# A fused two-layer transformer kernel: per-head loads of a broadcast row, one reordered score product, chores of VectorE and GpSimd at other places

**Trace summary.** One profiled execution on the slowest core, in us unless ns is written; L12 is line 12 of the kernel. 1 busy time (PEld: TensorE's weight loads), 2 busy tenths in 40 slices (PEclk: granted clock), 3 DMA queues, 4 the chain that ended last, 5 costly groups with the idle time before them and its releaser, 6 DMA issues. The chain is left out here.

```text
span 1674.9 us, 12901 instructions
## 1 busy us (share of the span) xinstructions
PE 1097.2 (66%) x3638; PEld 478.0 (29%) x3638; DVE 1299.8 (78%) x2234; ACT 1149.0 (69%) x876; POOL 472.3 (28%) x460
## 2 busy tenths in 40 slices
PE   2245556666657766776676657665218988889897
PEld 1001112222223222222222222223114453454544
DVE  5887779899889899899989977834776868878611
ACT  1499989899999999999999999982103333233221
POOL 3224223214114114212411310101553534524400
PEclk8566676667666766666676667676658989999999
DMA  1678897887889779878897888670000000000000
GB/s 42 163 160 198 176 185 170 187 178 161 184 177 189 159 174 190 182 155 177 181 188 152 189 182 179 138 183 0 0 0 1 0 0 13 0 13 0 1 13 13
DMA packets 107077, 194.96 MB, mean 116 GB/s; under 512 B 74080, under 2 KB 85088, under 8 KB 86496
## 3 DMA queue, kind: packets, MB, share of 16 engines
q0 software_dynamic: 18432, 134.23, 39.2%
q1 hardware_dynamic: 88544, 59.55, 15.3%
HBM read 40.39 MB, written 2.36 MB: 26 GB/s over the span
## 5 line engine op out<-in xcount | busy, mean ns | idle before, releaser
L1348 DVE SCALAR_TENSOR_TENSOR u<-scores,u 128x1024 f32<-128x1024 f32 x256 | 301.2, 1218 | 60.6 <-PE scores L442 58.1
L454 PE MATMUL bc_pv<-w,v_group 128*9 128x512 f32 x1024 | 265.8, 668 | 56.4 <-ACT w L807 56.4
L1329 DVE TENSOR_SCALAR u<-recip_q_bc,recip_k 128x512 f32<-128x512 f32 x512 | 218.5, 489 | 37.1 <-DMA v<-u 31.0
L442 PE MATMUL scores<-op_qk 64*128 64x512 bf16 x512 | 184.2, 479 | 95.0 <-DVE u L1348 84.8
L807 ACT ACTIVATE w<-w,curvature_sb 128x2048 f32<-128x2048 f32 x128 | 245.8, 1991 | 0.4
L801 ACT ACTIVATE w<-v 128x2048 f32<-128x2048 f32 x128 | 234.9, 1899 | 1.2 <-DMA v<-u 0.8
L676 PE MATMUL scores<-u,qk_rows 128*128 128x512 f32 x512 | 221.5, 594 | 0.0
L1069 POOL DMA_DIRECT2D v<-u x128 | 113.1, 902 | 295.0 <-ACT u L782 223.1
L1357 DVE SCALAR_TENSOR_TENSOR v<-u 128x2048 f32<-128x2048 f32 x64 | 155.9, 2440 | 0.0
L785 ACT ACTIVATE v<-v 128x2048 f32<-128x2048 f32 x64 | 120.2, 1900 | 32.2 <-DVE v L1357 32.2
L676 PEld LDWEIGHTS scores<-u,qk_rows 128*128 128x128 f32 x512 | 97.9, 191 | 124.3 <-issue 122.7
(11 more groups left out here) (268 smaller groups left out, 1892.0 us busy)
## 6 DMA issues: line engine op xcount, KB each, us to landing
v<-u POOLq DMA_DIRECT2D x128, 1024.0 KB, 10.4
recip_q_bc<-recip_q_rows SPq DMA_DIRECT2D x32, 1024.0 KB, 5.4
op_qk<-qk_rows SPq DMA_TRANSPOSE x128, 4.7
qk_rows<-in_h SPq DMA_DIRECT2D x2, 1024.0 KB
out_x<-x_res SPq DMA_DIRECT2D x8, 256.0 KB, 2.2
x_in<-in_x SPq DMA_DIRECT2D x24, 64.0 KB, 3.4
qk_rows<-in_w SPq DMA_DIRECT2D x3, 256.0 KB
u<-in_x SPq DMA_DIRECT2D x8, 64.0 KB, 2.1
```

What stands on the lines that cost most here:

```text
L442: ins = nc.tensor.matmul(SC[half][:, c, :], OP[64 * e:64 * e + 64, p, 1, kt * P:(kt + 1) * P], OP[64 * e:64 * e + 64, p, 0, :], start=True ...
L454: ins = nc.tensor.matmul(BCPV[32 * j:32 * j + HD + 1, :], VG[:, kt, j, :], W[:, j, kt * SEQ:(kt + 1) * SEQ], start=(kt == 0), stop=(kt == ...
L1329: ins = nc.vector.tensor_scalar(U[:, j, kt * SEQ:(kt + 1) * SEQ], RAS[:, j, :], rb, 1.0 / EPS, ALU.mult, ALU.min)
L1348: nc.vector.scalar_tensor_tensor(u, SC[half][:].rearrange("p a b -> p (a b)"), 0.0, u, ALU.max, ALU.mult).then_inc(S["u_done"], 1)
```

**Timings so far.**

| what | value |
|---|---|
| median of 3 runs | 1679.31 us (1673.08 to 1681.53) |
| profiled execution, its own time | 1676.69 us |
| span in the trace | 1674.9 us |
| PE busy | 1097.2 us (66%) |
| DVE (VectorE) busy | 1299.8 us (78%) |
| ACT (ScalarE) busy | 1149.0 us (69%) |
| POOL (GpSimd) busy | 472.3 us (28%) |
| queue of GpSimd's DMAs | 39.2% of 16 engines |
| queue of the other DMAs | 15.3% of 16 engines |

**Task.**

```
q, k, v = x@Wq.T + bq, x@Wk.T + bk, x@Wv.T + bv      # by heads
project(y) = y * tanh(c*|y|) / (c*|y| + eps)         # onto the ball, c = sqrt(|curvature|)
q, k, v = project(q) * sigmoid(radial), project(k), project(v)
dist2  = |q|^2 + |k|^2 - 2 q.k
cosh   = max(1 + 2*dist2 / max((1-|q|^2)(1-|k|^2), eps), 1 + eps)
scores = -arccosh(cosh) / (c + eps) / sqrt(8)
attn   = softmax(scores); out = (attn @ v) @ Wo.T + bo + x@Wb.T + bb
x = layernorm(x + out); x = layernorm(x + ffn(x))
```

**Patch.** The load of recip_q_bc is issued by heads, each after the r of that head, where one load waited for all four. In group 3 scores 1 stand ahead of the weighing of heads 0 and 1. The first four operations of project_to_ball become ball_scales and run in group 0, where they ran in group 1. GpSimd's residual sums and two of its squares move behind a wait for an r of the next group; VectorE's sums of those squares move with them. The transposition and the copy of the row of 1/(1-|q|^2) stand a little sooner. The line of names gets rq_loaded_0 to rq_loaded_3 for rq_loaded.

```diff
--- before.py
+++ after.py
...
@@ -358,35 +358,44 @@
                 need(sp, "rq_ev", b + 1, alone=True)
                 sp.dma_start(rq_rows[b].rearrange("h (t q) -> (h t) q", t=QT), RQT[:]).then_inc(S["rq_stored"], 16)
 
-            def load_rq(n):
+            def load_rq(n, j):
 
                 need(sp, "rq_stored", batch_count(n) * 4, alone=True)
-                need(sp, "r_done", 4 * n, alone=True)
-                rows = rq_rows[n // QT][ds((n % QT) * GH, GH), :].rearrange("a q -> (a q)")
-                sp.dma_start(RAS[:].rearrange("p a q -> p (a q)"), rows.partition_broadcast(P)).then_inc(S["rq_loaded"], 16)
+                need(sp, "r_done", 4 * n - 3 + j, alone=True)
+                row = rq_rows[n // QT][(n % QT) * GH + j, :]
+                sp.dma_start(RAS[:, j, :], row.partition_broadcast(P)).then_inc(S[f"rq_loaded_{j}"], 16)
 
             def prologue(sp):
                 store_rq(0)
-                load_rq(0)
+                for j in range(GH):
+                    load_rq(0, j)
                 sp.wait_ge(S["rows_spread"], 1)
                 turn_pair(0, 0)
                 turn_pair(0, 1)
                 turn_pair(1, 0)
-                load_rq(1)
+                for j in range(GH):
+                    load_rq(1, j)
 
             def body(sp, i, has, g, pre, proj):
                 if has(1):
                     turn_pair(i + 1, 1)
                 if proj and g in (0, 2, 3):
                     load_x(i + (8, 0, 7, 7)[g])
-                if g == 2 and pre:
-                    store_rq((i - g) // QT + 1)
+                late = g == 2 and pre
+                if has(2) and not late:
+                    load_rq(i + 2, 0)
                 if has(2):
                     turn_pair(i + 2, 0)
+                if late:
+                    store_rq((i - g) // QT + 1)
+                    load_rq(i + 2, 0)
+                if has(2):
+                    load_rq(i + 2, 1)
+                    load_rq(i + 2, 2)
                 if g == 3 and proj:
                     load_x(i + 8)
                 if has(2):
-                    load_rq(i + 2)
+                    load_rq(i + 2, 3)
 
             segments(sp, prologue, body, lambda sp: None, lambda sp: None)
 
@@ -554,14 +563,16 @@
                     turn_y1(i - 6)
                     ffn_up(i - 6, evacuated)
                     ffn_gate(i - 6)
+                if has(1) and g == 3:
+                    scores(i + 1, 1)
                 if has(-1):
                     weigh(i - 1, 0)
-                if has(1):
+                if has(1) and g != 3:
                     scores(i + 1, 1)
+                if g == 2 and pre:
+                    turn_rq((i - g) // QT + 1, i - 1 if has(-2) else 0)
                 if has(-1):
                     weigh(i - 1, 1)
-                if g == 2 and pre:
-                    turn_rq((i - g) // QT + 1, i - 1 if has(-2) else 0)
                 if g == 3 and proj:
                     turn_x(i + 7, gated)
                 if has(1):
@@ -872,7 +883,7 @@
                 for j in range(GH):
                     if has(0):
                         head_log(i, j)
-                    if j == 2 and g == 2 and pre:
+                    if j == 1 and g == 2 and pre:
                         keep_rq((i - g) // QT + 1)
 
             def last_root(count):
@@ -1105,17 +1116,18 @@
                 b = (i - g) // QT + 1
                 if has(0):
                     add(i, 0)
-                if g > 1 and proj:
-                    square_y(i + 6, g - 2)
                 if g == 0 and has(-1) and has(7):
                     square_y(i + 7, 3)
                 if has(0):
                     add(i, 1)
-                if g > 0 and proj:
-                    residual(i + 7)
                 if has(0):
                     add(i, 2)
                     add(i, 3)
+                if g in (1, 3) and proj:
+                    need(pool, "r_done", 4 * i + 5, alone=True)
+                    residual(i + 7)
+                if g == 3 and proj:
+                    square_y(i + 6, 1)
                 if g == 1 and pre:
                     need(pool, "r_done", 4 * i + 6, alone=True)
                     split_highs(b, i - 2 if has(-4) else None)
@@ -1125,6 +1137,10 @@
                     need(pool, "r_done", 4 * i + 5, alone=True)
                     split_lows(b, 1, True)
                     split_scalars(b)
+                if g == 2 and proj:
+                    need(pool, "r_done", 4 * i + 6, alone=True)
+                    residual(i + 7)
+                    square_y(i + 6, 0)
                 if has(0):
                     gather_v(i, g)
                 if g == 1 and pre:
@@ -1259,7 +1275,7 @@
                 link(nc.vector.tensor_tensor(NR[:, 0, :], NR[:, 0, :], NR[:, 1, :], ALU.add))
                 nc.vector.tensor_scalar(NR[:, 1, :], NR[:, 0, :], HALFC, None, ALU.mult).then_inc(S["sn_ready"], 1)
 
-            def project_to_ball(b, before):
+            def ball_scales(b):
 
                 base = [b * 7]
 
@@ -1277,6 +1293,9 @@
                 q = NR[:, 0, 0:NH * QT].rearrange("p (h t e) -> p h t e", t=QT, e=2)
                 link(nc.vector.tensor_tensor(q, q, RAD2.rearrange("p (h e) -> p h e", e=2).unsqueeze(2).to_broadcast([P, NH // 2, QT, 2]),
                                              ALU.mult))
+
+            def project_to_ball(b, before):
+
                 need(dve, "split_chain", b * 7)
                 nc.vector.tensor_tensor(YH[:].rearrange("p (m d) -> p m d", d=HD),
                                         YP[:, 0:NH, :, :].rearrange("p h t (e d) -> p (h t e) d", d=HD),
@@ -1319,7 +1338,7 @@
             def head_r(n, g, j):
 
                 pair = 2 * g + j // 2
-                dve.wait_ge(S["rq_loaded"], 16 * n + 16)
+                dve.wait_ge(S[f"rq_loaded_{j}"], 16 * n + 16)
                 if j == 0:
                     need(dve, "rb_ready", n - g + QT)
 
@@ -1475,6 +1494,7 @@
 
                 batch_squares(0)
                 norm_newton(0)
+                ball_scales(0)
                 project_to_ball(0, None)
                 square_yhat(0)
                 ball_norms(0)
@@ -1516,9 +1536,13 @@
                     head_u(i + 1, 1)
                 if has(-6):
                     finish_silu(i - 6)
+                if g == 0 and pre:
+                    ball_scales(b)
                 if has(1):
                     front(2)
                     head_u(i + 1, 2)
+                if g > 1 and proj:
+                    sum_squares(i + 6, g - 2)
                 if g == 3 and proj:
                     copy_x_turned(i + 7)
                 if has(-1):
@@ -1550,8 +1574,8 @@
                     head_v(i + 1, 3)
                 if has(-5):
                     stats_a(i - 5)
-                if g > 0 and proj:
-                    sum_squares(last, 3 if g == 3 else g - 1)
+                if g == 3 and proj:
+                    sum_squares(last, 3)
 
             X4 = XR[:, LAST:TILES, :]
 
```

More of the change, by code:

```diff
@@ L230, in emit @@
             ball_chain floored yhat_ready yhsq_ready scal_ready vp_ready rb_ready split_chain qk_ready
-            turned_0 turned_1 rq_ps rq_ev rq_stored rq_loaded score_ps r_done u_done v_done roots_done added_0 added_1 added_2 added_3 ln_done e_done pv_done first_root vg_ready ot_ev o_ps o_ev
+            turned_0 turned_1 rq_ps rq_ev rq_stored rq_loaded_0 rq_loaded_1 rq_loaded_2 rq_loaded_3 score_ps r_done u_done v_done roots_done added_0 added_1 added_2 added_3 ln_done e_done pv_done first_root vg_ready ot_ev o_ps o_ev
             rz_done on_ready ont_ps ont_ev wo_ps ya_done bna_done mva_ready rsta rsta_ready y1_ready y1t_ps y1t_ev
```

**Effect.** Change in run time: +1.3%.

The changed kernel takes 1699.76 us (median of 4 runs, 1697.45 to 1703.0) against 1677.32 us of the kernel before (4 runs): ratio 1.0128, 95% interval 1.0104 to 1.0153, so it is slower by 1.3%, or 22 us. Beside the experiments the kernel before was timed in 13 runs, with a median of 1678.42 us; one of them, at 2058.93 us with a granted clock of 0.54 where the others have 0.73 to 0.74, was a slow one and stays out of the ratios.

The account below looks back on a forecast made before the run. VectorE and ScalarE both bound a first-layer group of about 33 us. Groups 3, 1, 2, 0 sum to 1.0 + 1.8 + 0.6 - 1.8 = 1.6 us a batch, 10 to 11 us over six to seven batches: 1669 us (1656 to 1682).

Parts of the forecast that it names:

- Group 0 pays for the scales: Group 0: the scales' 2.38 us come in behind u 1, about 0.6 us is spare, so 1.8 us are lost.
- Group 1 gains 1.8 us: Group 1: the scales' 2.38 us leave, about 1.2 counting; most of ScalarE's 2.2 us of waits for v goes; 1.8 us gained.
- Group 2 gains 0.6 us: Group 2: v without GpSimd's work beside it gives 0.6 us.
- Group 3 gains 1.0 us: Group 3: scores 1 go into TensorE's gap, u 2 comes about 1 us sooner, most of VectorE's wait moves there.
- The load by heads frees no wait: Loading by heads gains nothing, as VectorE waited for no load of this tile in the window looked at.
- The rival that I had named: Group 0 pays all 2.38 us, group 3 gives nothing, small loads slow v's adds: 1692 us; chance of slower 0.10.

**Why the prediction was wrong.**

I had forecast 1669 us with a range of 1656 to 1682, and 10 to 11 us saved. The change made it 22 us slower, 1699.76 us.

The main cause: the four operations of VectorE that make the ball's scales were moved into group 0, where they hold VectorE back by 2.4 us against ScalarE. The two DMA transposes wait for the last scores, and so for VectorE; the accumulating DMA of head 0 waits for ScalarE's roots. Their distance shrank by this same amount: the pair was issued 3.5 and 2.3 us ahead of the DMA before, and 1.2 us ahead and 0.1 us behind it afterwards. Met like this, both stand still. The DMA landed 12.7 to 19.2 us after its issue in five groups (7.4 us in such a group before), and r 0 of group 1 (VectorE's first r there, written over a u that this DMA reads) waited 29.7 us for it in sum. With the scales back in group 1 and all the rest of the change kept, the kernel took 1655.06 us; with the scales left in group 0 and the meeting taken away, by a wait of GpSimd for the transposes, it took 1675.77 us; with the scales moved alone, and nothing else of the change, it took 1743.13 us. Between these kernels lie three differences: the stall, 1699.76 - 1675.77 = +24.0 us; the scales in group 0 without the stall, 1675.77 - 1655.06 = +20.7 us; all else, 1655.06 - 1678.42 = -23.4 us (1678.42 us is the kernel before beside the experiments). The second isn't the price of the scales alone, as it holds GpSimd's added wait and a change of TensorE's clock. Over five batches of the traces groups 0 took 11.2 us more, groups 3, where the clock was lower, 7.4 us more, and groups 1 and 2 together 3.0 us less. What of it the added wait costs wasn't tested. Of the third, 11.5 us lie in groups 3, where one part of the change is the scores put ahead of the weighings and the clock was higher too (below).

Step by step:

- Group 0 pays for the scales, 1.8 us. The right mechanism and nearly the size: the group went from 31.81 to 33.76 us, and over five batches by 2.2 us each. This is the step that failed, by what it left out. I priced the shift only where ScalarE waits for v, and not what else hangs on VectorE's u: the transposes, and with them the landing of head 0's DMA, 24.0 us.
- Group 1 gains 1.8 us, as the scales leave it and ScalarE waits less for v. It lost 3.6 us a batch by the stall. Without the stall, in the kernel with GpSimd's wait, a group 1 took 32.60 us where it took 33.72, so the gain is 1.1 us and the step too large even so. Most of it isn't the scales': with them back in group 1 and all else of the change kept it took 33.05 us. I had let 1.2 us of the scales' 2.4 count before scores 1 bind; they bind sooner, and u 1, which hardly waited for them before (0.04 us), waits 0.7 to 1.7 us in the kernel with GpSimd's wait.
- Group 2 gains 0.6 us, as v runs without GpSimd beside it. Missed. The v did fall to 2.28 us, but the group took 33.23 us after 32.57: a sum of squares of 0.54 us stands there now ahead of u 3, and u 1 waits 1.24 to 1.47 us for scores in three of five groups, where before it waited 0.60 us in three. Why those scores come later wasn't tested.
- Group 3 gains 1.0 us, since scores 1 go ahead of the weighings and the wait moves to u 2. Over five batches it gained 1.2 us each, but that nearness is luck: no group gained 1 us as I had it. In two groups the wait did move, with 3.36 and 3.85 us at u 2, and the group got no shorter (34.88 and 35.32 us, 34.98 and 35.01 before). In the three later ones TensorE did both weighings in 5.7 to 5.8 us and not 7.6, as its clock was higher, u 2 waited 0 to 1.2 us, and the group took 32.5 to 32.6 us.
- "The load by heads frees no wait", and four small loads might slow the sums. Wrong beside the stall: with one load of 1 MB in their place the kernel took 1737.49 us, 37.7 us more than the changed kernel. The small loads shorten the stall (head 0's DMA landed after 12.7 to 19.2 us with them, after 18.2 to 23.6 with the one load); what they give without a stall wasn't tested.

Group 3's clock is seen in two stretches of the trace after, 436.3 to 452 us and 579 to 595 us (us, busy by engine, then the mean granted share of TensorE's clock, where 1.00 is 2.4 GHz and 0.50 is 1.2 GHz, DMA share, GB/s):

```profile
436.30:452.00 15.70, 13.37 (x52) 4.91 (x53) 11.65 (x23) 11.56 (x9) 2.46 (x4) 0.61 1.11 202
579.00:595.00 16.00, 12.46 (x58) 5.05 (x58) 14.24 (x25) 14.75 (x10) 2.42 (x4) 0.81 1.08 207
```

and in the weighings themselves, in the timelines of these stretches:

```profile
443.78 7.62 PE L463 MATMUL bc_pv<-w,v_group 128*9 128x512 f32 x32
...
585.63 5.76 PE L463 MATMUL bc_pv<-w,v_group 128*9 128x512 f32 x32
```

In the trace before, the same stretch of group 3 had 0.73, and the two weighings took 5.17 and 3.61 us, 8.8 in sum:

```profile
566.00:582.00 16.00, 13.76 (x53) 5.07 (x54) 11.01 (x23) 14.44 (x10) 1.26 (x2) 0.73 1.04 194
...
571.58 5.17 PE L454 MATMUL bc_pv<-w,v_group 128*9 128x512 f32 x16
```

So this step took the weighings as they stood in one trace, while their length depends on the clock: those of heads 0 and 1 took 5.17 us there at a mean granted clock of 0.69, and in the trace after 5.06 us at 0.54 in one group and 3.18 us at 1.00 in another. The reordering came with a change of the clock as well. It also moves between kernels: with GpSimd's wait added, three of five groups 3 had weighings of 7.5 to 7.6 us and took 34.8 to 35.3 us, while with the scales back in group 1 all five had the clock at 1.00 in their weighings, of 6.0 us, and took 32.5 us. Why the clock rises sooner in some wasn't tested.

The rival that I had named (small loads slow the sums, 1692 us) had the right place, the landing of the accumulating DMA, and the wrong cause: with the small loads kept and the scales back in group 1, head 0's DMA landed within 7.6 us in every group 1, and the kernel took 1655.06 us.

**What to carry to other kernels.**

When a chore moves on one engine, list all that waits for that engine's later work, the DMAs too, and compare the issue times of transfers that two engines release: a shift of 2.4 us on VectorE cost 24.0 us more through transfers that met in five batches, twice the shift each time. Where a transfer lands late, look at the bytes moved in that stretch; 17 GB/s with 1 MB outstanding was a stall here and not a full queue, and a later issue landed earlier. A part of a change that is priced at nearly nothing may be worth timing alone: here one part hid a gain of 1.35% of the others.

**What the runs showed of the hardware.**

A DMA transpose and an accumulating DMA from GpSimd's queue can block each other when they start together. An 8 KB packet of the accumulating DMA takes 0.63 us in the traces and took up to 12.2 us then; transposes that land 5 us after their issue (3.4 us with no 1 MB load ahead of them) took up to 18.4 us in the changed kernel, and up to 38.9 us in the kernel with the scales moved alone. For the two issued at 494.86 and 496.1 us in the trace after, the profile has:

```profile
DMA to landing us min/median/max: 8.6/12.9/17.3
```

It is no matter of overlap alone: in the kernel before, transposes issued 3.5 and 2.3 us ahead of the DMA at 625.54 us landed 1.9 and 2.4 us after its issue, and nothing stalled. It depends on tenths of a microsecond. Counted from the issue of head 0's DMA, pairs issued at -1.3 and -0.1 us or later, up to +0.1 and +1.4 us, stalled; one at -1.5 and -0.3 us didn't. One pair at +0.1 and +1.5 us, in the kernel with the one load of 1 MB, was late in another way: its transposes took 25.8 and 25.9 us, while the DMA landed after 11.3 us without a long packet. Those issued 5.8 and 7.1 us behind head 0's DMA (1.9 and 3.2 us behind head 1's), in the first group of the kernel before, took 10.3 and 9.4 us to land, without one packet over 1.5 us. What in the DMA engines stands still isn't shown by these runs.

The Trainium skill ("DMA: Bandwidth & Descriptors", section "Queues, rings and completion order") says that each DMA engine takes turns between its queues, packet by packet. By that rule alone a packet would wait about as long as one of the other queue's takes. The trace doesn't agree for this meeting: a packet of 0.63 us took 12.2 us, while no packet of the transposes' queue took over 2.7 us in that stretch. The transposes issued into a running sum, which were slower (10.3 and 9.4 us) without a long packet, don't speak against it.
